# Convolution stage of an eight-stage transformer kernel: in its last pair, VectorE rounds the odd hidden tiles to bf16 and ScalarE the even ones

### What does this kernel compute?

```python
def act_quant(x):
    scale = 127.0 / jnp.clip(jnp.max(jnp.abs(x), axis=-1, keepdims=True), 1e-05)
    return jnp.clip(jnp.round(x * scale), -128, 127) / scale
...
h = bit_linear(x, w1)                 # act_quant(x) @ ternary(w1).T, 256 -> 1024
h = depthwise_conv1d(h.transpose(0, 2, 1), conv_w, conv_b)
h = h.transpose(0, 2, 1)
h = jax.nn.silu(h)
return bit_linear(h, w2)              # act_quant(h) @ ternary(w2).T, 1024 -> 256
...
x = x + _L1_ffn_ref(_layernorm(x, axis=-1), L1_ffn_w1, L1_ffn_conv_w, L1_ffn_conv_b, L1_ffn_w2)
x = x + _L2_xattn_ref(_layernorm(x, axis=-1), ...)
```

### Which lines change?

In the last pair (i = 3) ScalarE skips the odd tiles. For each odd tile VectorE drains and then executes one `tensor_scalar` that adds 12582912 and subtracts it again and writes bf16, right after the two multiplications of a step. The odd tiles are signalled by a semaphore of their own, `hq2`. The waits for a free `hr` buffer and TensorE's waits count accordingly. The first three pairs are as before.

```diff
+    Df.hq2 = sem("d_hq2")
...
             def scaled_hidden(g):
                 i, t = g // HT, g % HT
                 dve.wait_ge(Df.qb, i + 1)
-                if g >= 3:
+                if g >= 3 and (i < PAIRS - 1 or t < 3):
                     dve.wait_ge(Df.hq, g - 2)
+                elif g >= 3 and t % 2:
+                    dve.wait_ge(Df.hq, HT * i + t // 2)
                 dve.tensor_tensor(hr[:, g % 3, :], hc[:, i % 2, t, :], bank[6][:, :], ALU.mult).then_inc(Df.hm, 1)
+
+            def last_rounded(g):
+                t = g % HT
+                if t == 1:
+                    dve.wait_ge(Df.out, PAIRS - 1)
+                dve.drain()
+                dve.tensor_scalar(hq[:, t, :], hr[:, g % 3, :], MAGIC, MAGIC, ALU.add, ALU.subtract).then_inc(Df.hq2, 1)
...
                 if t >= 4 and i >= 1:
                     scaled_hidden(HT * (i - 1) + 2 * (t - 4))
                     scaled_hidden(HT * (i - 1) + 2 * (t - 4) + 1)
+                    if i == PAIRS:
+                        last_rounded(HT * (i - 1) + 2 * (t - 4) + 1)
...
             def rounded(g):
                 i, t = g // HT, g % HT
+                if i == PAIRS - 1 and t % 2:
+                    return
                 act.wait_ge(Df.hm, g + 1)
...
                     for k in range(HT):
-                        if t == 0:
-                            pe.wait_ge(Df.hq, i * HT + (k + 1))
+                        if t == 0 and i == PAIRS - 1 and k % 2:
+                            pe.wait_ge(Df.hq2, k // 2 + 1)
+                        elif t == 0:
+                            pe.wait_ge(Df.hq, i * HT + (k // 2 if i == PAIRS - 1 else k) + 1)
```

### What did one profiled run look like?

How to read it: one execution, slowest core, us unless ns; L and a number is a source line. 1 busy time by engine, 2 the same in 40 slices (tenths; PEclk the granted TensorE clock), 3 DMA queues, 4 the chain that set the end, 5 groups by cost and what they waited for, 6 DMA issues and landing times.

```text
span 1629.2 us, 26350 instructions
## 1 busy us (share of the span) xinstructions
PE 1438.7 (88%) x9842; PEld 1074.1 (66%) x9849; DVE 1072.1 (66%) x2358; ACT 755.6 (46%) x1264; POOL 116.5 (7%) x168
## 2 busy tenths in 40 slices
PE   7999999878897996799989999999988889999557
PEld 5666666557783443477786878787764677788446
DVE  4455575778877874687866465655458988886344
ACT  2211212257773666376672222222224877788323
POOL 1000000000000000111000000000010011001323
PEclk9999999989998997899998999999998999999779
DMA  9462202320000000000008910000100000010166
GB/s 323 167 207 78 78 1 78 127 85 14 14 3 0 1 1 1 25 14 1 14 2 265 303 43 1 1 1 0 33 7 7 1 7 2 7 31 24 41 186 180
DMA packets 60285, 96.62 MB, mean 59 GB/s; under 512 B 11091, under 2 KB 48972, under 8 KB 59982
## 3 DMA queue, kind: packets, MB, share of 16 engines
q1 hardware_dynamic: 57742, 78.50, 15.0%
q10 hardware_dynamic: 544, 12.16, 2.2%
q0 software_dynamic: 1872, 4.27, 0.7%
HBM read 73.21 MB, written 37.30 MB: 68 GB/s over the span
## 4 chain that ended last, share of the span: by engine, by line
PE 50%; issue 18%; DVE 15%; ACT 6%; DVEq 4%; DMA 2%; SPq 1%; POOL 1%; ACTq 1%; POOLq 1%
PE bank L1997 8%; PE bank L1998 8%; PE bank L1689 7%; PE bank L1667 7%; DVE MB L927 3%; PE bank L1794 3%; DVE plo L945 2%; PE bank L1845 2%; PE bank L1595 1%; PE bank L1765 1%; PE bank L1799 1%; PE bank L1798 1%; DMA jx<-copy_routed 1%; DVE raw L1211 1%; PE bank L1767 1%
## 5 line engine op out<-in xcount | busy, mean ns | idle before, releaser
L945 DVE TENSOR_TENSOR plo<-e,phi 120x512 f16<-120x512 f32 x256 | 179.1, 705 | 50.2 <-ACT phi L1419 46.5
L1413 ACT ACTIVATE e<-bank 120x512 f32<-120x512 f32 x256 | 150.6, 588 | 42.7 <-PE bank L1799 34.3
L927 DVE TENSOR_REDUCE MB<-bank 128x4 bf16<-128x480 f32 x256 | 155.9, 646 | 15.1 <-PE bank L1767 11.5
L1419 ACT ACTIVATE phi<-e 120x512 f16<-120x512 f32 x256 | 161.2, 630 | 8.8
L1344 ACT ACTIVATE act<-bank,bin 127x512 f32<-127x512 f32 x64 | 43.1, 687 | 167.2 <-DVE dec L757 163.2
L1667 PE MATMUL bank<-xT,winT 128*127 128x512 f32 (+1 forms) x256 | 114.6, 593 | 1.3 <-ACTq L1315 1.3
L1689 PE MATMUL bank<-woutT,msk 128*128 128x256 f32 (+1 forms) x512 | 115.1, 379 | 0.0
L676 DVE TENSOR_SCALAR high<-raw 128x512 int32<-128x512 int32 x96 | 41.0, 427 | 108.1 <-ACT raw L1548 60.9
L1689 PEld LDWEIGHTS bank<-woutT,msk 128*128 128x128 f32 (+1 forms) x512 | 96.8, 190 | 15.4
L556 POOL TENSOR_TENSOR veps<-mv,ceps 128x4 f32<-128x4 f32 x32 | 8.9, 278 | 1336.7 <-DVEq L647 1204.9
L1997 PE MATMUL bank<-hah,h1w 128*128 128x512 f32 x256 | 101.3, 396 | 3.6 <-DVE hal L679 3.6
(11 more groups left out here) (308 smaller groups left out, 3518.8 us busy)
## 6 DMA issues: line engine op xcount, KB each, us to landing
copy_routed<-zeros SPq DMA_DIRECT2D x1, 17028.0 KB
jw<-copy_experts SPq DMA_DIRECT2D x23, 385.0 KB, 3.3
seen<-in_h1T SPq DMA_DIRECT2D x8, 512.0 KB, 7.2
seen<-in_h2T SPq DMA_DIRECT2D x8, 512.0 KB, 4.9
h1w<-copy_h1T SPq DMA_DIRECT2D x1, 4096.0 KB, 16.7
h2w<-copy_h2T SPq DMA_DIRECT2D x1, 4096.0 KB, 14.3
ctxp<-in_ctxT SPq DMA_DIRECT2D x13, 240.0 KB, 3.0
jx<-copy_routed SPq DMA_DIRECT2D x23, 132.0 KB, 3.1
```

Of the source, the lines that this page charges most:

```text
L927: dve.tensor_reduce(MB[:, t, h0 // 8, SK + h0 % 8:SK + h0 % 8 + 4], b[:, 0:4 * SK].rearrange("p (h k) -> p h k", h=4), AX.X, ALU.max).then ...
L945: dve.tensor_tensor(plo[:, g % 3, :], e32[:, g % 3, :], phi[:, g % 3, :], ALU.subtract).then_inc(s.lo, 1)
L1413: act.activation(e32[:, g % 3, :], bank[2 + g % 3][0:SK, :], ACT.Exp).then_inc(s.exp, 1)
L1419: act.activation(phi[:, g % 3, :], e32[:, g % 3, :], ACT.Copy).then_inc(s.phi, 1)
```

### How fast was the old version?

| | |
|---|---|
| time, median of 3 (lowest to highest) | 1630.63 us (1630.32 to 1631.8) |
| the profiled execution: time, span | 1630.92 us, 1629.2 us |
| TensorE matmul busy | 1438.7 us, 88% |
| VectorE busy | 1072.1 us, 66% |
| ScalarE busy | 755.6 us, 46% |
| mean granted TensorE clock | 0.953 |

### What was predicted before the run?

The prediction took ScalarE's rounding of the last pair's eight tiles as the exposed limit, with VectorE limiting after the change. It summed 1630.6 - 3.8 = 1626.9 us, range 1624.7 to 1629.2.

### What happened to the run time?

About level: a run takes 0.2% less time than it did.

Over 22 executions of each kernel the changed one took 1629.92 us (median; 1626.52 to 1634.16) and the one before 1633.29 us (1630.32 to 1637.52). The ratio is 0.998, 95% interval 0.9972 to 0.9988: faster by 0.2%, or about 3.4 us (2.0 to 4.6). The first three executions of the kernel before, 1630.32 to 1631.8 us, lay at the low end of what it takes.

The account below looks back on a forecast made before the run.

Parts of the forecast that it names:

- ScalarE was said to be the limit before: Last pair, before the change: ScalarE's rounding sets the pace, eight tiles back to back in 11.33 us, about 1.4 us each.
- VectorE was said to become the limit: Last pair, after the change: VectorE needs 2.03 us per two tiles, ScalarE 1.4 us for the one it keeps.
- a rounding of 0.43 us: VectorE's one-operation rounding of an odd tile, estimated from an SBUF tensor_scalar of 128x512 at 427 ns.
- The buffer waits: VectorE's waits for free buffers in the last pair vanish once VectorE becomes the limit; no separate size given.
- The gain was put at 3.8 us: Last pair's rounding: last even tile leaves ScalarE at about 643.0 us against 646.77 us, 3.8 us sooner.
- its two drains of 0.16 us: VectorE's work per two tiles in the last pair includes two drains of about 0.16 us within 2.03 us.
- The 25 matmuls behind the stretch: After the last pair's rounding: 5.4 us before and after at clock 0.50; an earlier rise saves up to 2.5 us more.
- the first term: Whole kernel: the starting level of 1630.6 us, from which the 3.8 us gain is subtracted.
- strongest way to a slower kernel: VectorE rounding costs 1.4 us, gain nil; longer low-clock spell at attention's start gives 1634 us; chance of slower 0.03.

### Why was the prediction right about the mechanism and the gain, and wrong about the level and the range?

The main cause of the measured gain: in the last pair nothing overlaps with the rounding of the eight hidden tiles, and ScalarE's two activations per tile set its pace. With half of the tiles rounded on VectorE, the stretch from the first multiplication to the last bf16 tile shrank from 12.05 us to 8.06 and 8.05 us (two traces of the changed kernel). With TensorE's gaps filled by matmuls without a use, so that its granted clock stayed at 1.00, the stretch was still 12.05 and 8.05 us, so it does not hang on the clock. The whole kernel became 3.4 us faster over 22 executions of each kernel (ratio 0.998, 0.9972 to 0.9988), and 1.7 us over another 12 of the changed one against 33 of the one before (0.9985, 0.9973 to 0.9998). That the gain of the whole is the 4.0 us of the stretch is argued and not shown: the size fits both intervals, and of the steps compared in the traces only this one changed by the same amount in both traces of the changed kernel.

- ScalarE was said to be the limit before, at 1.4 us a tile. Shown: with only its removed activations put back, on scratch data, the stretch took 10.64 us, so 2.6 of the 4.0 us were lost; the other 1.4 us is its turn for the last odd tile, which nobody waits for there. The Trainium skill, "ScalarE: Activation LUTs", section "What ACT_TABLE_LOAD costs", gives an activation with a bias read per partition about 280 ns + 0.833 ns an element, from which I estimate 706 ns for 512; the trace agrees with 0.70 to 0.72 us.
- VectorE was said to become the limit at 2.03 us for two tiles, with a rounding of 0.43 us read from an int32 operation of the same shape. Measured: 1.95 us and 0.43 us; writing bf16 took no longer than writing f32, 0.43 us each when VectorE did the rounding in two operations. With two operations for each rounding the stretch grew by 1.5 us, with none it shrank by 1.3 us. That this operation costs 0.43 us where the multiplication of two tensors costs 0.69 us agrees with the Trainium skill, "VectorE: DVE Perf Modes", section "Mode 2×_2P — use both read ports for one tensor", which says that an f32 operation with one tensor input, from SBUF to SBUF, yields two results a cycle and one with two input tensors doesn't.
- The buffer waits were said to vanish. They did: VectorE ran through the stretch without a wait.
- The gain was put at 3.8 us and measured 4.0 us in the stretch. The sum had charged each step 0.08 us too much for its two drains of 0.16 us: the gap ahead of a rounding was 0.09 us and the one behind it 0.10 to 0.16 us.
- The 25 matmuls behind the stretch were said to stay at 5.4 us at a clock of 0.50. This step missed: the same 26 matmuls of the changed kernel took 4.42 us in one execution and 5.73 us in another, by when the clock rose (0.68 in the two microseconds from 648 us in the first, 0.50 in the second). In the six profiled executions with TensorE's gaps left as they are the 25 or 26 matmuls took 4.4 to 5.7 us, and 2.9 us in the two with the gaps filled. The Trainium skill, "TensorE: Matmul & The Clock Gate", section "What's actually happening", says that the number of slow matmuls at the start of a kernel differs from run to run; in these traces the time of such matmuls differs in the middle of a kernel too.
- The step that put the time out of the range is the first term of "1630.6 - 3.8 = 1626.9 us, range 1624.7 to 1629.2". It took the median of three executions, 1630.6 us, as a fixed level. Over 22 the kernel before has a median of 1633.29 us, 2.7 us higher, with a spread of 7 us; in two later series it had 1633.55 and 1633.52 us. The changed kernel's 1629.92 us lies 0.7 us above the range, with the gain near the forecast. The traces show how a level wanders: in eight profiled executions the reduction of the first pair's maxima, which no edit touched, came between 541.98 and 546.99 us, and the earliest was that of the trace that the prediction was made from.

The prediction's strongest way to a slower kernel, a VectorE rounding of 1.4 us, did not happen: with its drain it cost 0.52 us.

### What carries over to other kernels?

At the drained end of a pipeline, where nothing overlaps, a chain of element-wise steps costs its slowest engine's full time, and splitting tiles between two engines pays until the second engine becomes the limit: here 4.0 us, where 5.3 us were to be had if the odd tiles had cost nobody anything. For a gain of 0.2%, compare the stretch in the trace between two events that enclose the change, and a second trace of the same kernel; the whole time needs many executions, as 22 gave 3.4 us and 12 gave 1.7 us for the same change. A forecast of the whole time needs a level from more than three executions, or a range that allows for their spread.

### What did the runs show of the hardware that was not expected?

In these traces TensorE's low clocks (granted 0.50, 1.2 GHz) stand where it idles between short bursts: in the kernel before it was busy for 2.74 of the 10 us from 636 us, at 0.50. Where they begin and end differs between executions of one program: 26 matmuls took 4.42 or 5.73 us, and two f32 matmuls 2.08 us at 0.50 or 1.13 us. Filling the idle gaps with matmuls without a use held the clock at 1.00 and cut the last 25 from 5.4 to 2.9 us, but the whole time did not follow: of two kernels filled in this way, the changed one was 0.4% faster and the one before 0.2% slower than the unfilled kernel before.
